# Residual pieces of an FFN tile: one in each of row chunks 7 to 10, or two in each of 7 and 8

## The diff under test

The residual pieces of the last finished tile, the `last` events, are placed in quarter 2 of chunks 7, 8, 9 and 10, one in each. Before, they were in quarters 2 and 3 of chunks 7 and 8. As every engine follows the plan, the scaling, the addition and the store of a piece move together. Nothing else in the plan moves, in both FFN stages.

```diff
@@ def slots(self, tt)
         def a(*chunks):
             return [(i, c) for i in chunks for c in (2, 3)]
...
         if tt:
             place(self.finish_a(tt - 1), a(2, 3), (1, 1, 1, 1))
             place(self.finish_v(tt - 1), v(5, 6), (4, 2, 4, 2))
-            place(self.finish_y(tt - 1), a(7, 8), (1, 1, 1, 1))
+            place(self.finish_y(tt - 1), ((7, 2), (8, 2), (9, 2), (10, 2)), (1, 1, 1, 1))
```

## The program it belongs to

```python
def ffn(x):                      # I = 1408, weights decoded from 4 bits with scales per 128 inputs
    gate_up = einsum('bsh,oh->bso', x, w_gu)
    gate, up = gate_up[..., :I], gate_up[..., I:]
    h = silu(gate) * up
    y = einsum('bsi,hi->bsh', h, w_down)
    rms = sqrt(mean(y * y, axis=-1, keepdims=True) + 1e-6)
    return y / rms

x = x + 0.5 * ffn(layernorm(x))
x = x + attention(layernorm(x, ...))      # 16 heads of 32, causal
x = x + 0.5 * ffn(layernorm(x))
```

## Where the time went without the edit

| | us |
|---|---|
| median of 3 runs | 2636.36 (2633.56 to 2638.26) |
| the profiled execution, its own time | 2637.86 |
| its span in the trace | 2636.0 |
| first FFN stage, about | 0 to 660 |
| attention stage, about | 660 to 2120 |
| second FFN stage, about | 2120 to 2636 |

### Profiler output for the unedited kernel

How to read it: one execution, slowest core, us unless ns; L and a number is a source line. 1 busy time by engine, 2 the same in 40 slices (tenths; PEclk the granted TensorE clock), 3 DMA queues, 4 the chain that set the end, 5 groups by cost and what they waited for, 6 DMA issues and landing times. The chain is left out here.

```text
span 2636.0 us, 39763 instructions
## 1 busy us (share of the span) xinstructions
PE 2511.5 (95%) x14559; PEld 1060.8 (40%) x14559; DVE 1890.3 (72%) x3388; ACT 1492.3 (57%) x2861; POOL 1483.4 (56%) x1349
## 2 busy tenths in 40 slices
PE   6899999999999999999999999999999999999998
PEld 3444444444443333333344433333333444444443
DVE  7977777768668777767486687777666777777765
ACT  6666666655224666666622346666665466666664
POOL 3466666663314666667332256766673456666665
PEclk8999999999999999999999999999999999999999
DMA  2012211121122020200230310111004201111101
GB/s 65 18 47 80 81 44 45 49 96 63 34 58 60 5 50 6 66 6 3 86 124 33 90 28 19 38 31 41 4 4 164 100 17 49 48 48 49 49 33 48
DMA packets 78018, 130.58 MB, mean 50 GB/s; under 512 B 19551, under 2 KB 24698, under 8 KB 77694
## 3 DMA queue, kind: packets, MB, share of 16 engines
q1 hardware_dynamic: 77822, 128.05, 15.7%
HBM read 68.23 MB, written 31.46 MB: 38 GB/s over the span
## 5 line engine op out<-in xcount | busy, mean ns | idle before, releaser
L106 POOL TENSOR_TENSOR sb<-sb,sb 128x512 f32<-128x512 f32 (+6 forms) x1333 | 1475.9, 1133 | 1137.0 <-ACT sb L103 426.5
L97 PE MATMUL pp<-sb,sb 128*128 128x512 f16 (+9 forms) x11128 | 2062.8, 421 | 41.4 <-DVE sb L112 13.0
L97 PEld LDWEIGHTS pp<-sb,sb 128*128 128x128 f16 (+3 forms) x11128 | 770.0, 102 | 1119.8 <-issue 304.1
L103 ACT ACTIVATE sb<-pp 128x512 f32<-128x512 f32 (+6 forms) x1395 | 666.3, 550 | 418.5 <-PE pp L97 406.4
L97 PE MATMUL ps<-sb,sb 128*128 128x512 f16 (+6 forms) x2888 | 747.8, 346 | 51.6 <-ACT sb L103 17.5
L118 DVE TENSOR_REDUCE sb<-ps 128x1 f32<-128x512 f32 (+3 forms) x772 | 492.2, 668 | 159.2 <-PE ps L97 157.0
L103 ACT ACTIVATE sb<-sb 128x512 f16<-128x512 f32 (+5 forms) x545 | 335.8, 623 | 477.9 <-DVE sb L112 335.5
L112 DVE SCALAR_TENSOR_TENSOR sb<-ps,sb,sb 128x512 f32<-128x512 f32 x437 | 318.2, 747 | 136.7 <-PE ps L97 78.0
L97 PEld LDWEIGHTS ps<-sb,sb 128*128 128x128 f16 (+3 forms) x2888 | 247.9, 98 | 393.7 <-DVE sb L118 111.6
L112 DVE SCALAR_TENSOR_TENSOR sb<-pp,sb,sb 128x512 f32<-128x512 f32 x447 | 324.0, 745 | 84.3 <-PE pp L97 83.1
L103 ACT ACTIVATE sb<-pp,sb 128x512 f32<-128x512 f32 x325 | 218.0, 676 | 126.5 <-PE pp L97 105.0
(11 more groups left out here) (27 smaller groups left out, 365.7 us busy)
## 6 DMA issues: line engine op xcount, KB each, us to landing
sb<-sb SPq DMA_DIRECT2D x144, 128.0 KB, 2.4
sb<-L_attn_X SPq DMA_DIRECT2D x64, 256.0 KB, 3.4
sb<-xa SPq DMA_DIRECT2D x64, 256.0 KB, 4.3
sb<-xc SPq DMA_DIRECT2D x64, 256.0 KB, 3.4
xa<-sb SPq DMA_DIRECT2D x32, 256.0 KB, 2.0
xc<-sb SPq DMA_DIRECT2D x32, 256.0 KB, 4.8
out<-sb SPq DMA_DIRECT2D x32, 256.0 KB, 2.0
sb<-sb SPq DMA_DIRECT2D x48, 96.0 KB, 2.1
```

The costliest lines, as they stand in the source:

```text
L97: return self.e.matmul(*a, **k) if self.e else self
L103: return self.e.activation(*a, **k) if self.e else self
L106: return self.e.tensor_tensor(*a, **k) if self.e else self
```

## Forecast, written ahead of the run

TensorE, busy about 97% of the FFN stages, was taken to bound them. From 2636.4 us, 21.6 us gained from the GpSimd backlog and 40 us lost to late loads gave 2655 us, slower, range 2624 to 2678 us.

## On the chip

The edit cost 0.58% of the run time.

The changed kernel takes 2651.9 us (median of 4 runs, 2648.75 to 2653.58) against 2636.66 us: ratio 1.0058, interval 1.0046 to 1.007. It is slower by 15.2 us. Its profiled execution took 2652.39 us, with a span of 2650.6 us.

A forecast was written before the change was run, and what follows sets the result against it.

The forecast's parts named there:

- The gain per tile: FFN stages, chunks where two pieces share: two chunks a tile lose 0.9 us, six tiles per stage, 21.6 us gained.
- When the loads leave: DMA queue behind the fourth store: first residual load goes from 2257.6 to 2270.3 us.
- How long the loads take: Tile boundary: eight back-to-back loads take 9 to 10 us, landing at 2279 to 2280 us; VectorE comes 5 us late.
- Four loads alone: DMA queue: four of the loads land 4.7 us after the first issue.
- What TensorE loses: Tile boundaries: banks and VectorE idle time hide about 1 us; TensorE loses some 4 us at ten, 40 us.
- The way to the other side: Tile boundaries: eight loads land in 6 us, banks hide the wait, gain alone remains, 2615 us; chance of faster 0.14.

## Looking back

### Why the prediction was right, and which of its terms were off

**The main cause.** The fourth residual store moved from chunk 8 to chunk 10, and the DMA queue, which issues in order here, held the residual loads and the next tile's input loads behind it. The input then landed 4 to 6 us after VectorE wanted it, at ten tile boundaries. When the kernel before was given the late loads alone, by a wait ahead of its residual loads until chunk 10's gated product was made, the time rose from 2636.21 to 2682.0 us. With the spread pieces kept and only the input loads put ahead of the residual loads, it fell to 2611.65 us. With the spread pieces placed one chunk earlier, in chunks 6 to 9, it fell to 2610.43 us. The change is the sum of a gain of about 25 us, from GpSimd's backlog that is gone, and a cost of about 40 us (2651.9 - 2611.65), and it measured 2651.9 against 2636.66 us.

**The forecast of 2655 us, slower, holds**, and its mechanism with it. That it came within 3 us of the measured time is partly luck: in the cost, a clock term that was left out and standing time that was put too high nearly cancelled. Step by step:

- *The gain per tile.* The forecast said that two chunks of each of twelve tiles lose 0.9 us to the GpSimd backlog, 21.6 us in all. Those chunks take 6.48 us in the changed kernel instead of 7.39 us, so the 0.9 us is right.
- *A gain left out.* The last tile of each stage was not counted, because it has no transposes of a next tile. It has the same backlog. In the first stage of the kernel before, the silus of its chunks 7, 8 and 9 start 7.39 and 7.38 us apart (timeline, ScalarE):

```profile
605.72 0.63 ACT L103 ACTIVATE sb<-sb 128x512 f32<-128x512 f32 x1 [1.61 <-DVE sb L112]
...
613.11 0.63 ACT L103 ACTIVATE sb<-sb 128x512 f32<-128x512 f32 x1 [1.60 <-DVE sb L112]
...
620.49 0.63 ACT L103 ACTIVATE sb<-sb 128x512 f32<-128x512 f32 x1 [2.82 <-DVE sb L112]
```

  In the changed kernel they are 6.15 and 6.16 us apart:

```profile
616.77 0.63 ACT L103 ACTIVATE sb<-sb 128x512 f32<-128x512 f32 x1 [2.22 <-DVE sb L112]
...
622.92 0.63 ACT L103 ACTIVATE sb<-sb 128x512 f32<-128x512 f32 x1 [2.22 <-DVE sb L112]
...
629.08 0.63 ACT L103 ACTIVATE sb<-sb 128x512 f32<-128x512 f32 x1 [2.22 <-DVE sb L112]
```

  In the second stage it is 7.38 us before and 6.16 us after. Two chunks of 1.2 us in each of two stages are about 5 us. The gain by these rows is then 21.6 + 5 = 26.6 us, and with the input in time the kernels measured 24.6 and 25.8 us below the one before. This term of the sum was mis-sized.
- *When the loads leave.* Forecast: the first residual load leaves 12.7 us later than before. Measured against the silu of chunk 10 of the same tile, it left 10.09 us ahead of it in the kernel before (2257.60 against 2267.69 us) and 2.56 us behind it in the changed one (2278.96 against 2276.40 us). That is 12.65 us later.
- *How long the loads take.* The eight were estimated at 9 to 10 us. From the first load to the first statistic it was 8.2 to 10.0 us at the ten boundaries, 9.0 us on average, and the statistic waited 4.0 to 5.8 us, 4.9 us on average. So the forecast of 5 us late stands. Four loads alone were put at 4.7 us; in a second-stage tile of the kernel before they took 5.3 us. The sum did not use that term.
- *What TensorE loses.* Forecast: 4 us of standing at each of ten boundaries, 40 us. The total is right, 40.3 us. Its make-up is not. The timelines of the changed kernel show TensorE standing 2.5 to 3.8 us at each boundary, 30.8 us at the ten. The four PSUM banks between TensorE and the engines that empty them, and VectorE's own idle time, hid nearer 2 us of the 5 than 1. Most of the rest is slower work, and the forecast had no such term. The profiled kernel with spread pieces and the input loads put first has this line:

```profile
PE 2506.1 (96%) x14559; PEld 1060.7 (41%) x14559; DVE 1889.1 (72%) x3388; ACT 1492.5 (57%) x2861; POOL 1483.9 (57%) x1349
```

  Against it the span of the changed kernel is longer by 2650.6 - 2608.0 = 42.6 us. Of this, TensorE's idle time is 28.0 us (129.9 against 101.9) and its busy time 14.6 us (2520.7 against 2506.1), for the same instructions. The busy part is nearly all the clock. At eight of the ten boundaries the granted clock fell to 0.50 while TensorE stood or right behind it. The eight stretches last 37.5 us together, and TensorE was busy for 33.8 us of them, at 1.2 instead of 2.4 GHz. At full clock this would be an estimated 16.9 us of work, so an estimated 16.9 us is lost. Over the span the mean granted clock is 0.989 against 0.995. The Trainium skill, "TensorE: Matmul & The Clock Gate", section Terms, puts the penalty at throttled time times the share of pulses withheld. By that rule the difference of the mean clocks gives an estimated 0.006 x 2650.6 = 16 us (13 to 19 us with the rounding of the means), and the trace agrees with 14.6 us.
- *The way to the other side.* Faster by the gain alone, had the eight loads landed within 6 us. They took over 8 us. That outcome appeared only once the input loads no longer stood behind the residual loads or the late store: 2611.65 and 2610.43 us, where the forecast put it at 2615.

### What to carry to other kernels

Before moving a small step later in a plan, look at what stands behind it in every queue that issues in order. A store that moved by 12.7 us cost nothing that can be measured by itself, but the input loads behind it then landed 4 to 6 us too late. Spreading work over chunks pays where a shared engine runs a backlog (five operations on end became three and one), and the price can be avoided by placing it earlier, or by issuing first the load that is wanted first. Here either turned a loss of 15 us into a gain of about 25 us.

### What the runs showed of the hardware that was not expected

A stand of TensorE of a few microseconds at a boundary costs more than itself. In the changed kernel 28.0 us of extra idle time came with 14.6 us of slower work, nearly all of it at half the granted clock, so each microsecond of standing cost 1.5 us here. With the late loads alone, in the kernel before, it was nearly the same: 31.9 us of extra idle time and 13.2 us of extra busy time, 1.4 us for each. There the clock fell at all ten boundaries.

In the changed kernel two of the ten boundaries had no fall. TensorE stood 1.81 and then 0.87 us at the one, 1.95 and then 0.87 us at the other. But another boundary, with 1.74 and then 0.87 us, had one, so these rows do not tell from the length of the stand alone when the clock falls. Shorter stands did not bring it about: two chunks a tile in the kernel before have one of 0.73 us each, and its granted clock stays at 1.00 through the second stage's middle (2150 to 2450 us).
